# Row scales spread by TensorE, second heads pulled forward, first tokens finished first: a gated attention and feed-forward block on eight cores

## The chip, the cores and the metric

The kernel runs on all 8 cores of one Trainium2 chip. Each core takes one of the 8 sequences, 256 tokens of width 1024, and streams the whole set of feed-forward weights for itself. The cores exchange nothing. The metric is the device time in microseconds of the slowest core.

Engines are named as in the profile: PE (TensorE), DVE (VectorE), ACT (ScalarE), POOL (GpSimd), and SP, which here only issues DMAs.

## The reference

For each sequence, `x + tanh(g_x) * autocorrelation(layernorm(x), ctx, ctx)`, and then the same shape again with a quantised gated feed-forward:

```
corr = ifft(fft(q) * conj(fft(k)))             # per head and channel, 256 lags
w, idx = top_k(corr, 11); w = softmax(w)       # the 11 largest lags
out[t] = sum_i w_i * v[min(t + idx_i, 255)]
x = x + tanh(g_xattn) * out

y = layernorm(x); y = y * rsqrt(mean(y*y) + eps) * rms_weight
q, s    = round(y / s), max|y| / 127           # one scale per token
Wq, ws  = round(W / ws), max|W row| / 127      # one scale per row of Wg, Wu, Wd
gate = (q @ Wgq.T) * s * wsg.T;  up = (q @ Wuq.T) * s * wsu.T
h = silu(gate) * up
q2, s2 = round(h / s2), max|h| / 127
out = (q2 @ Wdq.T) * s2 * wsd.T
x = x + tanh(g_ffn) * out
```

Wg and Wu are 2752 x 1024, Wd is 1024 x 2752, all f32. The kernel quantises them itself, so every weight row needs its largest value before anything can be done with it.

## The kernel before

**Attention.** The 8 heads of 128 channels are worked as two halves h = 0 and 1 of 512 channels. Fourier transforms are f32 matmuls with a constant table. For each half: spectra (PE), products of queries and keys (DVE `products`), correlations (PE), the largest lags and their weights (DVE `largest`, `keep`; ACT), spectra of the weights (PE), weighted products (DVE `weighted`, POOL `key_products`, `held_products`), and `aggregate(h, t)` on PE for token tile t, 8 matmuls of 512 columns for t = 0 and 5 for t = 1. `residual(h, t)` on DVE adds it to x. After the last one the tokens are normalised (`normalised`, `mean_square`, `token_scales`), rounded by ACT, and transposed by PE (`queries(t)`).

**Weight units.** The weights come in 30 units. Unit u = 0 to 20 is 128 rows of gate and of up (1 MB), unit 21 is the last 64 rows of each (0.5 MB), units 22 to 29 are 128 rows of Wd each (1.376 MB). Each unit goes through the same stations:

1. SP loads it (`load`). There are 4 raw buffers for gate and up units, and Wd units share that room. The load of unit u waits until PE has transposed the unit that had the buffer (u - 4 for gate and up).
2. DVE takes the largest of each row (L803), the scale `ws` (L809) and its inverse `rw` (L815).
3. POOL rounds the unit in place (L541, L545).
4. PE transposes it into PSUM tiles, two per gate and up unit, three per Wd unit (L1111, L1118). There are 4 such tile slots, used in turn, so a tile waits until the one four before has been emptied.
5. ACT copies the tiles to bf16 in SBUF (L625).

**Steps.** The gate and up product is done in 22 steps, listed in `STEPS` as (token tile, pair of units). In step n, PE runs `gate_up(n)` (8 matmuls of 512 columns, L1229) into one of 4 PSUM banks given out in turn by the list `WORK`, and then transposes units up to `TURNED[n]`. DVE runs `gate(n)` (L1010), which multiplies the bank by the row scales `srow` and frees it, and then takes the largest of units up to `MAXED[n]`. ACT runs `silu(n)` and then empties the tiles of the units that PE has turned up to that step. POOL multiplies silu by up (`multiply(n)`) and then rounds units. `gate(n)` has three buffers, so from n = 3 on it waits for `multiply(n - 3)`. Every engine runs its own list in order; there is no scheduler. Tables of numbers (`Q_AFTER`, `MAXED`, `ROUNDED`, `TURNED`, `H_AFTER`) set how the lists are woven.

`Q_AFTER` is the number of units that are through all stations before the queries are turned and the steps begin.

**Row scales.** A scale lies on the partition of its weight row, but is needed along the free axis on every partition. `turn(k)` on PE transposes a group of columns of `ws`, `send_scales(k)` on ACT copies it to SBUF and writes it to DRAM, and `spread_scales(k)`, also on ACT, waits for that write and reads it back, broadcast to all partitions. Group 0 holds the first 12 units, and it must be there for `gate(0)`.

**The end.** When all steps of token tile t are done, `rounded(t)` on DVE scales and rounds the hidden values, PE transposes them (`hidden_tiles(t)`, L1244), and `down` multiplies them by Wd in five pieces (L1278): (tile 0, first 512 outputs), (1, first 512), (0, next 256), (0, last 256) and (1, next 256), (1, last 256).

## Time and profile before

| | us |
|---|---|
| median of 3 runs (lowest to highest) | 243.11 (242.47 to 246.57) |
| the profiled execution's own time | 243.25 |
| its span on the slowest core (core 7) | 241.4 |
| spans of the other cores | 225.4 to 236.6 |
| busy: PE / DVE / POOL / ACT | 185.4 / 166.1 / 114.4 / 104.7 |

The span is from the first to the last instruction on a core; 1.85 us of the time lie outside it. Times below are from the span's start on core 7. The page's slices of busy time show an engine near its limit or not, the chain that ended last shows what the end waited for, and a timeline shows which instruction an idle engine was waiting for (in square brackets, with the releaser). A busy share alone says little here, since stages with different limits follow each other.

### The profile page before, as it was taken

Reading aid. Unit: us, or ns where it says so; the run is one execution under the profiler, and the core shown is the slowest. Engines: PE = TensorE matmul, PEld = TensorE weight load, DVE = VectorE, ACT = ScalarE, POOL = GpSimd, SP = SyncE. Lnnn points to the kernel's source line nnn. Section 1 sums busy time; section 2 is a strip of 40 time slices with the busy share of each in tenths; the row PEclk is TensorE's granted clock in tenths of the full one; section 3 lists DMA queues with packets and bytes.
Section 4 is the critical chain, followed back from the end, with each engine's and each line's share of the span. In section 5 each row is a group of like instructions: output and inputs, shape, how many; then the busy total and the mean of one; then the engine's idle time right before and its main releaser. Section 6 shows DMA issues by size and latency. Waiting matters only on the chain.

```text
span 241.4 us, 3002 instructions; the slowest of 8 cores (225.4 to 241.4 us)
## 1 busy us (share of the span) xinstructions
PE 185.4 (77%) x1088; PEld 107.2 (44%) x1088; DVE 166.1 (69%) x274; ACT 104.7 (43%) x151; POOL 114.4 (47%) x101
## 2 busy tenths in 40 slices
PE   0686994998989999218599349949929779589994
PEld 0135652493544446113265134635506445435573
DVE  0679899999984999810799565668486949984113
ACT  2141566440764305802554074466536292855200
POOL 0018910779459984200398381926545643622120
PEclk9977987688888888655768756877866879979999
DMA  5997999148490502989048917891999960002012
GB/s 142 241 312 267 314 257 324 58 174 217 145 313 26 174 0 76 373 252 248 12 158 205 348 75 254 243 318 38 264 259 342 334 260 0 1 0 58 32 46 87
DMA packets 9162, 43.74 MB, mean 181 GB/s; under 512 B 1418, under 2 KB 2110, under 8 KB 5308
## 3 DMA queue, kind: packets, MB, share of 16 engines
q1 hardware_dynamic: 7904, 40.11, 51.1%
q10 hardware_dynamic: 1244, 3.44, 6.0%
q8 instruction: 9, 0.15, 0.2%
q14 instruction: 5, 0.04, 0.1%
HBM read 40.90 MB, written 1.08 MB: 174 GB/s over the span
## 4 chain that ended last, share of the span: by engine, by line
PE 31%; DMA 26%; DVE 26%; ACT 7%; SPq 4%; issue 3%; POOL 1%; ACTq 0%; DVEq 0%
DVE am L803 11%; DMA raw<-in_wgu 10%; PE work L1278 9%; PE work L1229 6%; DMA raw<-in_wgu_last 4%; PE slots L1111 4%; DMA raw<-in_wd 4%; ACT wT L625 4%; PE work L1182 3%; DMA region<-gu_scales 3%; DMA gu_scales<-turned 3%; DMA wd_scales<-turned 2%; DVE ws L809 2%; PE work L1166 2%; PE work L1175 2%
## 5 line engine op out<-in xcount | busy, mean ns | idle before, releaser
L803 DVE TENSOR_REDUCE am<-raw 128x2 f32<-128x2048 f32 (+2 forms) x28 | 67.1, 2396 | 14.2 <-DMA raw<-in_wgu 4.9
L541 POOL TENSOR_SCALAR raw<-raw,rw 128x1024 f32<-128x1024 f32 x43 | 47.6, 1120 | 37.5 <-DVE rw L815 37.5
L625 ACT ACTIVATE wT<-slots 128x1024 bf16<-128x1024 f16 (+1 forms) x49 | 46.2, 1023 | 21.2 <-PE slots L1111 16.4
L1229 PE MATMUL work<-wT,region 128*128 128x512 bf16 x160 | 49.4, 468 | 5.7 <-ACT region L625 5.7
L1111 PE MATMUL slots<-ident,raw 128*128 128x128 f16 x344 | 28.4, 249 | 5.0 <-ACT wT L625 3.0
L1111 PEld LDWEIGHTS slots<-ident,raw 128*128 128x128 f16 x344 | 25.3, 113 | 12.6 <-issue 5.4
L625 ACT ACTIVATE region<-slots 128x1024 bf16<-128x1024 f16 (+1 forms) x26 | 23.1, 960 | 16.6 <-DMA gu_scales<-turned 5.7
L1229 PEld LDWEIGHTS work<-wT,region 128*128 128x128 bf16 x160 | 17.5, 116 | 28.7 <-issue 26.1
L1010 DVE TENSOR_TENSOR const<-work,region 128x512 f32<-128x512 f32 (+1 forms) x15 | 10.0, 673 | 23.8 <-DMA region<-gu_scales 12.9
L1125 PE MATMUL work<-region,const 128*128 128x512 f32 x28 | 17.5, 773 | 9.7 <-DVE region L827 7.2
L601 POOL TENSOR_TENSOR region<-const 128x256 f32<-128x256 f32 x13 | 9.4, 725 | 28.7 <-ACT const L760 28.5
L760 ACT ACTIVATE const<-const,cols 128x256 f32<-128x256 f32 x13 | 6.6, 511 | 29.5 <-DVE const L1010 29.5
L545 POOL TENSOR_SCALAR raw<-raw,rw 128x2752 f32<-128x2752 f32 (+1 forms) x6 | 13.8, 2302 | 10.9 <-DVE rw L815 10.9
L676 ACT ACTIVATE region<-work 128x512 f32<-128x512 f32 x18 | 10.5, 597 | 19.3 <-PE work L1125 15.5
L1278 PE MATMUL work<-region 128*128 128x512 bf16 (+1 forms) x88 | 16.8, 347 | 0.2 <-ACT region L625 0.2
L1118 PE MATMUL slots<-ident,raw 128*128 128x128 f16 (+1 forms) x132 | 10.8, 242 | 6.9 <-POOL raw L545 6.7
L1125 PEld LDWEIGHTS work<-region,const 128*128 128x128 f32 x28 | 6.1, 236 | 18.4 <-DMA const<-in_const 10.9
L1062 DVE SCALAR_TENSOR_TENSOR const<-work,cols,const 128x512 f32<-128x512 f32 (+1 forms) x5 | 3.2, 644 | 16.0 <-PE work L1278 16.0
L1118 PEld LDWEIGHTS slots<-ident,raw 128*128 128x128 f16 (+1 forms) x132 | 9.3, 109 | 9.3 <-ACT region L625 8.3
L1278 PEld LDWEIGHTS work<-region 128*128 128x128 bf16 x88 | 8.7, 102 | 7.9 <-issue 3.7
L809 DVE TENSOR_SCALAR ws<-am 128x2 f32<-128x2 f32 (+1 forms) x30 | 10.6, 354 | 1.0
L617 POOL TENSOR_TENSOR xl<-xl,const 128x512 f32<-128x512 f32 x3 | 3.8, 1264 | 15.6 <-DVE const L1062 15.6
(105 smaller groups left out, 257.9 us busy)
## 6 DMA issues: line engine op xcount, KB each, us to landing
raw<-in_wgu SPq DMA_DIRECT2D x21, 1024.0 KB, 9.1
raw<-in_wd SPq DMA_DIRECT2D x6, 1376.0 KB, 9.8
region<-in_wd SPq DMA_DIRECT2D x2, 1376.0 KB, 14.2
region<-gu_scales ACTq DMA_DIRECT2D x1, 1536.0 KB, 8.3
region<-gu_scales ACTq DMA_DIRECT2D x5, 256.0 KB, 7.0
region<-in_ctx SPq DMA_DIRECT2D x2, 512.0 KB, 8.3
xl<-in_x SPq DMA_DIRECT2D x4, 256.0 KB, 7.2
region<-region SPq DMA_DIRECT2D x4, 256.0 KB, 6.1
```

The lines of the kernel that those rows point to most:

```text
L541: pool.tensor_scalar(raw_gu(u)[:, g, :], raw_gu(u)[:, g, :], rw[:, u, g:g + 1], LOW_MAGIC, ALU.mult, ALU.add).then_inc(rounded_by_pool, 1)
L545: pool.tensor_scalar(t, t, rw[:, u, 0:1], LOW_MAGIC, ALU.mult, ALU.add).then_inc(rounded_by_pool, 1)
L625: act.activation(out_ap, src, ACT.Copy, bias=-HALF_MAGIC).then_inc(slot_free, 1)
L676: act.activation(out_ap, full(act, *name), ACT.Copy).then_inc(freed(*name), 1)
L803: dve.tensor_reduce(am[:, u, 0:n], src, AX_X, ALU.max, apply_absolute_value=True).then_inc(row_max_done, 1)
L809: dve.tensor_scalar(ws[:, u:end, 0:n], am[:, u:end, 0:n], 1.0 / QMAX, 1e-8, ALU.mult, ALU.max).then_inc(row_scale_done, end - u)
L1010: dve.tensor_tensor(gs[n % GS_SLOTS][:, 0:c], bank[:, 0:c], srow[:, p % ROW_PAIRS, 0:c], ALU.mult).then_inc(freed("gu", n), 1)
L1111: mm = pe.transpose(dst[:, blk - b0, :], low(src), ident16[:, :])
L1118: mm = pe.transpose(dst[0:r, blk - b0, :], low(raw_wd(u - NI)[:, blk * P:blk * P + r]), ident16[:, :])
L1125: filled(pe.matmul(use(name, h, i), table(first, i), src[:, i, :], start=True, stop=True), name, h, i)
L1229: mm = pe.matmul(bank, x, w, start=(k == 0), stop=(k == NK - 1))
L1278: mm = pe.matmul(bank, q2[0:n, i, t * P:(t + 1) * P], weights_of[0:n, i, :], start=(i == 0), stop=(i == NI - 1))
```

## The change

- **Scales.** `turn`, `send_scales`, the two DRAM tensors and the DMAs go. `spread(p)` on PE now makes the scales of one pair of units: four f32 matmuls of 128 x 128 (three for the last pair) whose stationary operand is one column of `ws`, broadcast, and whose moving operand is the identity. `spread_scales(p)` on ACT copies the bank (128 x 512) to SBUF. Four pairs are spread before step 0, the others after steps 3, 5, 7, 9, 11, 13 and 15, and Wd's in two pieces near the end. `gate(n)` waits for that copy in place of a DMA.
- **Attention.** The correlations of the second heads come ahead of the weight spectra of the first; `aggregate(0, 1)` comes ahead of the second heads' weight spectra; fewer weight units are woven in.
- **Order of the steps.** `Q_AFTER` goes from 12 to 9. `STEPS` mixes the two token tiles earlier. The second tile's queries are transposed after step 3 in place of step 1. All steps of token tile 0 are done by step 17, and four Wd units (26 to 29) are scaled after the last step.
- **The end.** The pieces of `down` are woven with the last Wd units, and the last result pieces are re-cut.

```diff
-Q_AFTER = 12
+Q_AFTER = 9
-STEPS = ([(0, p) for p in range(6)] + [(1, 0), (1, 1), (0, 6), (1, 2), (1, 3), (0, 7), (0, 8), (1, 4), (0, 9), (1, 5),
-         (0, 10)] + [(1, p) for p in range(6, PAIRS)])
-MAXED = [13, 14, 15, 16, 17, 18, 19, 20, 21, 22, 23, 24, 25, 25, 26, 27, 27, 28, 28, 29, 30, 30]
-ROUNDED = MAXED[:-2] + [29, 30]
-TURNED = [12, 12] + MAXED[:-2]
-TURNED[-1] = 29
+STEPS = [(0, 0), (0, 1), (0, 2), (0, 3), (1, 0), (0, 4), (1, 1), (0, 5), (1, 2), (1, 3), (0, 6), (1, 4), (0, 7), (1, 5),
+         (0, 8), (1, 6), (0, 9), (0, 10), (1, 7), (1, 8), (1, 9), (1, 10)]
+MAXED = [11, 12, 13, 14, 15, 16, 17, 18, 19, 20, 21, 22, 23, 23, 24, 24, 25, 25, 26, 26, 26, 26]
+TURNED = [9, 9, 9, 10, 10, 11, 12, 13, 14, 15, 16, 17, 18, 19, 21, 22, 22, 23, 23, 24, 25, 25]
-H_AFTER = (28, 29)
+H_AFTER = (25, 26)
+Q_STEP = 3
+SPREAD_AT = {3: 4, 5: 5, 7: 6, 9: 7, 11: 8, 13: 9, 15: 10}
+SPREAD_FIRST = 4
...
-                act.activation(row, full(act, "sc", k)[0:n, 0:P], ACT.Copy).then_inc(freed("sc", k), 1)
-                wait_emptied(act, "sc", k)
-                act.dma_start(to, row).then_inc(scales_out[k], 16)
-            def spread_scales(k):
-                act.wait_ge(scales_out[k], 16)
-                act.dma_start(dst, src.partition_broadcast(P)).then_inc(rows_in[k], 16)
+            def spread_scales(p):
+                c = 3 * P if p == PAIRS - 1 else 4 * P
+                act.activation(dst[:, 0:c], full(act, "sc", p)[:, 0:c], ACT.Copy).then_inc(freed("sc", p), 1)
...
-            send_scales(0)
+            for p in range(SPREAD_FIRST):
+                spread_scales(p)
...
             for n in range(len(STEPS)):
                 silu(n)
-                if n in SENT_AT:
-                    send_scales(SENT_AT[n])
                 if n in SPREAD_AT:
                     spread_scales(SPREAD_AT[n])
                 weights(evicted(n))
...
-                dve.wait_ge(rows_in[k], 16)
+                wait_emptied(dve, "sc", p)
...
+            def spread(p):
+                pe.wait_ge(row_scale_done, columns[-1][0] + 1)
+                bank = use("sc", p)
+                for n, (u, g) in enumerate(columns):
+                    mm = pe.matmul(bank[:, n * P:(n + 1) * P], ws[:, u, g:g + 1].broadcast_to([P, P]), ident,
+                                   start=True, stop=True)
+                filled(mm, "sc", p)
...
+            for p in range(SPREAD_FIRST):
+                spread(p)
             queries(0)
-            gate_up(0)
-            gate_up(1)
-            queries(1)
-            for n in range(2, len(STEPS)):
+            for n in range(len(STEPS)):
                 gate_up(n)
+                if n == Q_STEP:
+                    queries(1)
                 weights(TURNED[n])
+                if n in SPREAD_AT:
+                    spread(SPREAD_AT[n])
...
+            weights(H_AFTER[1])
+            spread(PAIRS)
             filled(down(use("down", 0, 0), 0, 0, wdT_0), "down", 0, 0)
             hidden_tiles(1)
-            weights(UNITS)
+            weights(H_AFTER[1] + 1)
             filled(down(use("down", 1, 0), 1, 0, wdT_0), "down", 1, 0)
+            weights(UNITS - 2)
             bank = use("down", 0, 1)
             down(bank[:, 0:2 * P], 0, 4, wdT_1)
+            filled(down(use("down", 1, 1)[:, 0:2 * P], 1, 4, wdT_1), "down", 1, 1)
+            weights(UNITS)
+            spread(PAIRS + 1)
             filled(down(bank[:, 2 * P:4 * P], 0, 6, wdT_2), "down", 0, 1)
```

PE at the start of the steps, before. `slots<-ident,raw` x16 is the transpose of one unit, `slots<-ident,region` the queries, `work<-wT,region` x8 one `gate_up`, `work<-const,ws` the scales:

```order
L1111 MATMUL slots<-ident,raw 128x128 x64
L1256 MATMUL work<-const,ws 24x128
L1214 MATMUL slots<-ident,region 128x128 x8
L1229 MATMUL work<-wT,region 128x512 x16
L1214 MATMUL slots<-ident,region 128x128 x8
L1229 MATMUL work<-wT,region 128x512 x8
L1256 MATMUL work<-const,ws 4x128
L1111 MATMUL slots<-ident,raw 128x128 x16
L1229 MATMUL work<-wT,region 128x512 x8
L1111 MATMUL slots<-ident,raw 128x128 x16
```

The same place with the change (the row numbers of its file are smaller; L1084 is the transpose, L1186 the queries, L1201 `gate_up`, L1228 the scales):

```order
L1084 MATMUL slots<-ident,raw 128x128 x48
L1228 MATMUL work<-const,ws 128x128 x16
L1186 MATMUL slots<-ident,region 128x128 x8
L1201 MATMUL work<-wT,region 128x512 x32
L1186 MATMUL slots<-ident,region 128x128 x8
L1084 MATMUL slots<-ident,raw 128x128 x16
L1228 MATMUL work<-const,ws 128x128 x4
L1201 MATMUL work<-wT,region 128x512 x16
L1084 MATMUL slots<-ident,raw 128x128 x16
L1228 MATMUL work<-const,ws 128x128 x4
```

The first unit turned within the steps is unit 12 after `gate_up(2)` before, and unit 9 after `gate_up(3)` now; the next one comes a step later before (unit 13), and two steps later now (unit 10, after `gate_up(5)`).

DVE at the same place, before (`am<-raw` is the largest of a unit, `const<-work` or `gs<-work` a gate):

```order
L1010 TENSOR_TENSOR const<-work,region 128x512 x2
L803 TENSOR_REDUCE am<-raw 128x2
L809 TENSOR_SCALAR ws<-am 128x2
L815 RECIPROCAL rw<-ws 128x2
L1010 TENSOR_TENSOR gs<-work,region 128x512
L803 TENSOR_REDUCE am<-raw 128x2
```

And now:

```order
L988 TENSOR_TENSOR const<-work,region 128x512
L782 TENSOR_REDUCE am<-raw 128x2
L788 TENSOR_SCALAR ws<-am 128x2
L794 RECIPROCAL rw<-ws 128x2
L988 TENSOR_TENSOR const<-work,region 128x512
L782 TENSOR_REDUCE am<-raw 128x2
```

Before, unit 13 is the first in this piece, after gates 0 and 1; now it is unit 10, between gates 0 and 1, and from there on one unit stands between every two gates up to unit 21.

## Rows read from the trace of the kernel before

**Rows 1.** The page: span, and busy time of each engine.

```profile
span 241.4 us, 3002 instructions; the slowest of 8 cores (225.4 to 241.4 us)
PE 185.4 (77%) x1088; PEld 107.2 (44%) x1088; DVE 166.1 (69%) x274; ACT 104.7 (43%) x151; POOL 114.4 (47%) x101
```

**Rows 2.** The chain that ended last, ahead of step 0: start, us, what.

```profile
93.36 7.45 ACT wT L625 x8
...
100.92 6.99 DMA gu_scales<-turned
107.93 8.26 DMA region<-gu_scales
```

**Rows 3.** Busy time by stretch, columns PE, PEld, DVE, ACT, POOL, clock, DMA, GB/s.

```profile
103.40:116.30 12.90, 7.21 (x31) 3.11 (x30) 0.02 (x1) 2.48 (x3) 0.00 (x0) 0.57 0.77 223
116.30:160.60 44.30, 31.45 (x203) 17.47 (x201) 30.84 (x37) 20.19 (x30) 26.83 (x28) 0.72 0.64 202
160.60:217.90 57.30, 45.83 (x325) 27.08 (x326) 44.65 (x61) 32.02 (x47) 28.57 (x23) 0.79 0.52 170
217.90:241.40 23.50, 19.82 (x160) 13.24 (x158) 5.17 (x9) 5.18 (x6) 3.79 (x3) 1.00 0.17 57
```

**Rows 4.** Timeline of DVE: start, us, instruction, idle before and its releaser.

```profile
72.92 2.35 DVE L900 TENSOR_TENSOR region<-region,work 128x1024 f32<-128x1024 f32 x2 [1.25 <-PE work L1166]
...
136.70 2.29 DVE L803 TENSOR_REDUCE am<-raw 128x2 f32<-128x2048 f32 x1 [2.93 <-DMA raw<-in_wgu]
```

**Rows 5.** Timeline of PE, attention's end and the first products.

```profile
78.91 4.44 PE L1175 MATMUL work<-region,const 128*128 128x512 f32 x8
...
92.63 3.43 PE L1111 MATMUL slots<-ident,raw 128*128 128x128 f16 x48
...
109.51 5.81 PE L1229 MATMUL work<-wT,region 128*128 128x512 bf16 x16 [5.69 <-ACT region L625]
```

**Rows 6.** Timeline of PE around step 7, and of ACT: silu, its table load.

```profile
142.21 1.95 PE L1111 MATMUL slots<-ident,raw 128*128 128x128 f16 x16 [2.59 <-ACT wT L625]
143.95 3.62 PE L1229 MATMUL work<-wT,region 128*128 128x512 bf16 x8
147.37 1.26 PE L1111 MATMUL slots<-ident,raw 128*128 128x128 f16 x16
148.45 2.27 PE L1229 MATMUL work<-wT,region 128*128 128x512 bf16 x8
...
140.06 0.51 ACT L760 ACTIVATE const<-const,cols 128x256 f32<-128x256 f32 x1 [6.87 <-DVE const L1010]
...
116.93 1.28 ACT L760 ACT_TABLE_LOAD   x1
```

**Rows 7.** Loads of unit 16 (at 122.9) and unit 23 (at 155.3), alone in flight.

```profile
L465 SPq DMA_DIRECT2D raw<-in_wgu x1: 327/327/327, 122.9 to 122.9; - x1
DMA to landing us min/median/max: 4.8/4.8/4.8
...
L470 SPq DMA_DIRECT2D raw<-in_wd x1: 327/327/327, 155.3 to 155.3; - x1
DMA to landing us min/median/max: 7.5/7.5/7.5
```

**Rows 8.** Groups of instructions, shapes apart: count | busy, mean ns | idle before.

```profile
L803 DVE TENSOR_REDUCE am<-raw 128x2 f32<-128x2048 f32 x21 | 47.8, 2276 | 5.4 <-DMA raw<-in_wgu 4.9 <-DVE region L845 0.5
L676 ACT ACTIVATE region<-work 128x512 f32<-128x512 f32 x18 | 10.5, 597 | 19.3 <-PE work L1125 15.5 <-PE work L1166 2.3 <-PE work L1159 1.5
L1150 PE MATMUL work<-const,region 128*128 128x128 f32 x64 | 9.6, 320 | 0.0
L601 POOL TENSOR_TENSOR region<-const 128x256 f32<-128x256 f32 x13 | 9.4, 725 | 28.7 <-ACT const L760 28.5
```

**Rows 9.** Timeline of PE, products after the last unit's transposes.

```profile
222.56 7.62 PE L1278 MATMUL work<-region 128*128 128x512 bf16 x44 [0.17 <-ACT region L625]
230.11 2.68 PE L1278 MATMUL work<-wT,region 128*128 128x256 bf16 x22
```

More of the change, by code:

```diff
@@ L227, in program @@
         rw = sb("rw", [P, UNITS, 2])
-        turned = [sb(f"turned{k}", [24, P]) for k in range(2)]
         gs_2 = sb("gs_2", [P, 4 * P])
@@ L733, in _ @@
             held(1)
+            weights(3)
+            odd(1)
             weight_spectra(0, 0)
-            weights(3)
             weight_spectra(0, 1)
-            odd(1)
-            weights(4)
+            weights(5)
             exponents(1)
-            weights(5)
             normalise_weights(1)
@@ L1048, in _, with scale_down @@
             rounded(1)
+            def scale_down(n):
+                name, t, first, c = FINALS[n]
+                wait_emptied(dve, "sc", PAIRS + first // (4 * P))
+                if n >= 2:
+                    dve.wait_ge(added_by_pool, n - 1)
+                dve.scalar_tensor_tensor(out=o[n % 2][:, 0:c], in0=full(dve, *name)[:, 0:c], scalar=one(s2g, t),
+                                         in1=wsd_rows[:, first:first + c], op0=ALU.mult, op1=ALU.mult).then_inc(down_scaled, 1)
+                if n < 2:
+                    dve.wait_ge(down_scaled, n + 1)
+                    dve.sem_inc(freed(*name), 1)
+            dve.wait_ge(out_scale_done, NT)
+            weights(UNITS - 2)
+            scale_down(0)
+            weights(UNITS)
             u, t = UNITS - 1, raw_wd(NK - 1)[:, LAST_SPLIT:I]
@@ L1201, in _ @@
             aggregate(0, 0)
-            weights(7)
+            aggregate(0, 1)
             weight_transposes(1)
             weight_spectra(1)
-            aggregate(0, 1)
-            weights(8)
+            weights(6)
             aggregate(1, 0)
```

151 lines of the change are left out of this document (53 added, 98 removed).

## The prediction, made before the change was run

> **What bounds the kernel now.** The page comes first: no engine is full over the span; DVE, with 166.1 us busy of 241.4, is idle for 75 us, and PE's 185.4 us [rows 1] hold pipelined matmuls, so it is not at its peak either. The question is therefore who waits for whom. The chain that ended last shows one plain hole: after the copies of the last weight units (93.4 to 100.8) it runs 6.99 us through the write of the row scales to memory and 8.26 us through their broadcast back, until gate 0 at 116.3 [rows 2]. In that stretch DVE was busy for 0.02 us of 12.9 [rows 3]. After it, the table by stretch shows 44.3 us with DVE busy 30.8, then 57.3 with DVE busy 44.7: the steps are not at any engine's limit, they wait for each other. The timeline tells for what: DVE waited for a load of raw weights (2.93 us at 136.7) [rows 4], and PE's transposes waited for ACT's copies (2.59 us at 142.2) [rows 6]. So the steps are bound by the round of a weight buffer: load, largest, rounding, transpose, copy, next load. The last 23.5 us are PE's products, 19.8 busy at full clock, with DVE at 5.2 [rows 3].
>
> **Up to gate 0: a gain.** The products of the second heads were ready at 75.3 [rows 4], but PE began to aggregate them at 78.9 [rows 5], since the end of the first heads' aggregation and one unit's transposes stood between. Both now come earlier, and I put the products themselves 0.5 us earlier, since two of the nine units that DVE took ahead of them now come behind. The last aggregation ends at 88.4 in place of 92.6 [rows 5]. Units 6 to 8 then need 6 copies of 0.93 (7.45 / 8) [rows 2] from 89.0: 94.6. The 16 scale matmuls have no row. The nearest is the f32 product of 128 x 128 with two records each: 9.6 us for 32 of them, 0.30 each [rows 8], so 4.8 in all, beside those copies. The ends are nothing, if all hide, and 9.6, if the broadcast column doubled it. I take 4.8, since operands and shape are the same but for the broadcast; from 92.6 on, the last of four bank copies of 0.60 [rows 8] ends at 98.0. Rounding (an estimate: 1.1, from the 0.93 of a copy as wide), transposes 1.0 (half of 1.95 [rows 6]), copy 1.0 and a `gate_up` of 2.9 (5.81 / 2) [rows 5] give gate 0 at 104.1, **12.2 us earlier**, but with three units fewer turned. The other 35 scale matmuls, about 10 us, lie in PE's idle time; ACT pays 13 copies of 0.6 and saves 8 small ones and its DMA waits.
>
> Here the Trainium skill speaks against so large a gain: "DMA: Bandwidth & Descriptors", in the anatomy of one DMA, puts a transfer at about 2.0 us plus bytes over 436 GB/s. By that the two scale DMAs (12 KB, 1.5 MB) would, as an estimate, take 7.6 us together, and half of the gain would be gone. This trace measured 15.25 [rows 2], and that decides.
>
> **Steps 0 to 12: the price.** What the tables do to the round of a buffer matters more. Before, PE turned unit n+10 in step n, whose buffer went to unit n+14, and DVE asked for that unit after gate n+2: the load had a lead of two steps. Now PE turns unit n+5 in step n, its buffer goes to unit n+9, and DVE asks for it before gate n. The load is issued after `gate_up(n)` and needed before gate n; it is never hidden. A load alone in flight took 4.8 us [rows 7]; with its issue 4.9. Largest and two small operations are 2.6, a gate 0.7 [rows 4, 8], silu 0.5 [rows 6], a unit's copies 1.9, a spread copy 0.6, transposes of a unit 1.1 and `gate_up` 2.3 [rows 6].
>
> Two chains follow. (a) The transpose in step n needs the tile slots that ACT empties after silu(n-2): gate n-2, silu 0.5, spread 0.6 (odd steps), copies 1.9, last tile 0.6, load 4.9, largest 2.6, gate 0.7: **11.8 us for two steps**. (b) Steps 5, 7, 10 and 12 need, in `gate_up`, the unit turned a step or two before: from silu through copies 1.9, `gate_up` 2.3, transposes 1.1, load 4.9, largest 2.6, gate 0.7 it is **14.0 us**, with a spread copy 14.6.
>
> Followed on core 7: the four first `gate_up` end at 111.5. ACT stands in its list before `queries(1)`, which comes only then: transposes 1.0, copy 1.0, a table load 1.3 [rows 6], silu 0.5, POOL 0.7 [rows 8], gate 3 ends at 116.7. Gate 5: +14.6 = 131.3. Gate 6: one `gate_up` and one unit's transposes more, plus a spread, +4.5 = 135.8. Gate 7: +14.0 = 149.8. Gates 9 and 11 by chain (a): 161.6, 173.4. Gates 8 and 10: 154.4 and, by (b), 168.4. Unit 21: 168.4 + 5.8 to its load, 4.5 for 0.5 MB behind unit 22, 1.5 for the largest: **all gate and up units are scaled at 180, against 160.6 before**. So the 12.2 gained turn into 19.4 lost.
>
> **From there to the end.** Unit 23's load can go out at 186.6 (silu and copies 2.4, `gate_up` 2.3, transposes 1.1, after gate 12 at 180.7); it takes 7.5 [rows 7], the largest 3.4: 197.5. Unit 24 lands at about 200.5, unit 25 at about 206.5; with the gates between them DVE is through at 211.2. Gates 19 to 21, five group maxima, a wait for POOL and the two roundings take 11.8: 223. PE's first `down` waits for unit 25's copies until 224.8. Then, in order: 5.0; hidden tiles with copies 3.3; 5.0; unit 27 with copies 3.3; 5.3; units 28 and 29, whose 44 blocks ACT copies at 0.12 each (0.93 / 8), 5.9; 5.3. The last matmul ends at 257.9 (22 products of 256 columns are 2.68, and of 512 twice that [rows 9]); 3.4 us later, as before, the span ends: 261.3. What is really gained here is cover: before, 7.62 + 2.68 = 10.3 us of products [rows 9] followed the last unit that now lie ahead of it.
>
> **Sum** against the span of 241.4: -12.2 (gate 0), +31.6 (steps to unit 21), +0.5 (end; the cover of 10.3 is eaten by Wd units that arrive later) = 261.3. With 1.85 outside the span 263.2; I take 262, a microsecond off for `gate_up` 0 and 1 counted at the low clock. The profiled execution's 243.25 is the median (243.11) within 0.1, so both serve as base; within 2% is 238.2 to 248.0, about what a measurement of this kernel can tell from no change.
>
> **Rivals.**
> - *The lead is lost only in part* (17%). A step shorter here and there: if chain (b) bites once in place of four times, three times 3 us go, and if the scale DMAs, which no longer run, had slowed the loads before (DMA share 0.64 in the steps [rows 3]), some 5 us more in the Wd units: 262 - 14 = 248. For it: nothing but the roundness of my chain. Against it: each link is an order written in the lists.
> - *Faster* (8%): the stream keeps the pace of before. 44.3 us for units 13 to 21 (8.5, as the last is half) [rows 3] is 5.2 each; from 104.1, 11.5 such give 163.9, then 80.8 less the cover of 10.3: 234.4, with 1.85 236. The place is DVE's wait for raw weights in steps 3 to 12. I count 35 us of waits there (76 less 40 of work), where 13.5 stood before (44.3 less 30.8). It decides where they fall to about 20: then 15 go there and up to 10.3 at the end. Loads landing in half their time would do it, and 4.8 [rows 7] was the shortest.
> - *PE falls to its lower clock in the longer idle stretches* (13%). After 2.6 us of idle the transposes took 1.95 in place of 1.26 and `gate_up` 3.62 in place of 2.27 [rows 6], at a mean granted clock of 0.72 (between its levels of 1.2 and 2.4 GHz) [rows 3]. PE will idle for 10 us before `gate_up(7)` and for 2 to 5 before 10, 12 and 14. Four times 2.0 us: 270.
>   The Trainium skill, "TensorE: Matmul & The Clock Gate", in its part on the HAM clock gate, holds the throttled clock for the default that activity lifts; by that rule this rival would be the rule, not the exception, and the trace's row agrees.
> - *The scales don't pay in the way said*: if the broadcast column is slow (0.6 each) gate 0 comes 5 us later, which chain (a) passes on: 267. It is in the upper part of the range.
>
> **Numbers.** My own case has 62%: 262, from 253 to 269: the scale matmuls hidden (3 less) or doubled (4.8 more), six loads in series a little slower (3 more), and the steps on cores with a higher clock (6 less). Slower by over 2%: 62 + 13 + 5 (the slow half of the first rival) = 80%. Within 2%: 12%. Faster: 8%. The range of 8 in 10 reaches from 245, into the first rival, to 271.
>
> **What would show it.** Gate 0 near 104; if it is later than 110, the scales or attention are mis-sized. DVE's waits for `raw<-in_wgu` of 4 to 10 us in steps 4 to 10, with SP issuing loads 4 to 14 us apart and each landing in about 5. PE idle for about 10 us before `gate_up(7)`, released by ACT's copies. The last of units 0 to 21 at 175 to 185. The prediction is wrong if these loads are issued in pairs ahead of need, or DVE's idle time between gate 3 and unit 21 is under 20 us.

## The result, and the profile after

The changed kernel took 277.34 us (median of 4 runs, 275.49 to 280.91) against 243.03 us (242.47 to 246.57) for the kernel before on the same chip: a ratio of 1.140, interval 1.120 to 1.161. A second chip gave 274.61 against 242.50, ratio 1.1375 (1.1152 to 1.1597). The forecast was 262 us, with 245 to 271 as its range. The sign was right. The size was not: 34 us slower, where 19 had been worked out. In some executions the cores of one die, or a pair of them, run at a lower clock and take some per cent longer, so below a ratio with its interval stands only where enough undisturbed executions of both kernels are there, and medians elsewhere.

The page of the changed kernel, core 7 (the slowest; the profiled execution took 275.49 us). The slices cut the span into 40 of 6.8 us each; the groups are count | busy, mean ns | idle before.

```profile
span 273.7 us, 3186 instructions; the slowest of 8 cores (266.3 to 273.7 us)
PE 200.0 (73%) x1182; PEld 121.5 (44%) x1182; DVE 164.6 (60%) x273; ACT 109.4 (40%) x156; POOL 116.0 (42%) x102
...
PE   0669737989979969959119468385973995998875
...
DVE  1678979399794883942640444466428496987002
...
PEclk9999995998868875877757757757585789599998
...
L782 DVE TENSOR_REDUCE am<-raw 128x2 f32<-128x2048 f32 (+2 forms) x28 | 67.2, 2399 | 50.1 <-DMA raw<-in_wgu 38.3
...
L1201 PE MATMUL work<-wT,region 128*128 128x512 bf16 x160 | 52.9, 497 | 26.1 <-ACT wT L622 24.8
```

DVE's work is as before, 164.6 us for 166.1 [rows 1]. What grew is its idle time: 109 us for 75. The largest of a weight unit waited 38.3 us for loads of gate and up units, where it had waited 4.9 in all [rows 8]. The slices show where: from the 18th to the 30th DVE is never above 6 tenths; over the whole stretch from gate 0 to unit 21 it is busy 49% of the time (39.91 of 81.70 us, below), where it had been at 70% [rows 3].

Busy time by stretch, from gate 0 to unit 21, from there to the second rounding, and from there to the end. Columns PE, PEld, DVE, ACT, POOL, clock, DMA share, GB/s.

```profile
106.90:188.60 81.70, 53.91 (x320) 31.85 (x318) 39.91 (x50) 25.23 (x35) 32.56 (x34) 0.69 0.37 127
188.60:234.90 46.30, 33.66 (x241) 22.28 (x242) 29.97 (x45) 25.73 (x37) 18.45 (x17) 0.73 0.53 185
234.90:273.70 38.80, 31.17 (x255) 20.63 (x253) 18.02 (x21) 15.08 (x19) 14.14 (x8) 0.94 0.17 62
```

The first row has no engine over two thirds busy, and the DMA engines at 0.37, down from 0.64 [rows 3]. Nothing is at a limit; everything waits in turn. DVE's timeline tells for what. In brackets: the idle time before, and its releaser.

```profile
106.92 0.69 DVE L988 TENSOR_TENSOR const<-work,region 128x512 f32<-128x512 f32 x1 [5.33 <-PE work L1201]
...
121.28 2.29 DVE L782 TENSOR_REDUCE am<-raw 128x2 f32<-128x2048 f32 x1 [2.41 <-DMA raw<-in_wgu]
...
132.61 2.29 DVE L782 TENSOR_REDUCE am<-raw 128x2 f32<-128x2048 f32 x1 [7.94 <-DMA raw<-in_wgu]
...
153.13 2.29 DVE L782 TENSOR_REDUCE am<-raw 128x2 f32<-128x2048 f32 x1 [12.84 <-DMA raw<-in_wgu]
...
155.76 0.69 DVE L988 TENSOR_TENSOR const<-work,region 128x512 f32<-128x512 f32 x1
...
165.87 2.29 DVE L782 TENSOR_REDUCE am<-raw 128x2 f32<-128x2048 f32 x1 [4.99 <-DMA raw<-in_wgu]
...
187.06 1.22 DVE L782 TENSOR_REDUCE am<-raw 128x1 f32<-128x1024 f32 x1 [3.25 <-DMA raw<-in_wgu_last]
...
203.66 3.02 DVE L782 TENSOR_REDUCE am<-raw 128x1 f32<-128x2752 f32 x1 [6.42 <-DMA raw<-in_wd]
```

One whole round can be read off between gate 6 and gate 7, as four engines hand it on. ACT, then PE, then the load that PE's transposes release:

```profile
140.32 0.51 ACT L741 ACTIVATE const<-const,cols 128x256 f32<-128x256 f32 x1 [1.53 <-DVE const L988]
140.74 1.92 ACT L622 ACTIVATE wT<-slots 128x1024 bf16<-128x1024 f16 x2
```

```profile
142.80 3.48 PE L1201 MATMUL work<-wT,region 128*128 128x512 bf16 x8 [12.02 <-ACT wT L622]
146.11 1.23 PE L1084 MATMUL slots<-ident,raw 128*128 128x128 f16 x16
...
148.30 2.28 PE L1201 MATMUL work<-wT,region 128*128 128x512 bf16 x8
```

```profile
L460 SPq DMA_DIRECT2D raw<-in_wgu x1: 328/328/328, 147.4 to 147.4; - x1
...
DMA to landing us min/median/max: 5.7/5.7/5.7
```

Gate 6 ends at 140.3, silu and two copies last until 142.7, `gate_up` and the transposes until 147.4. In that instant the load goes out; it lands at 153.1, where DVE has stood for 12.84 us, and gate 7 ends at 156.5. That is the prediction's chain (b), link by link. It was priced at 14.0 us and took 16.2: `gate_up` 3.48 for 2.3, the load 5.7 for 4.9.

### The profile page after: what moved, and what is told of

Its sections match the earlier page's. It is cut to its first block, busy times and chain, and to the rows that moved or that the text cites. A ratio compares the mean times of both kernels' runs of the same rounds, so it can differ in the third digit from the quotient of the medians.

```text
span 273.7 us, 3186 instructions; the slowest of 8 cores (266.3 to 273.7 us)
## 1 busy us (share of the span) xinstructions
PE 200.0 (73%) x1182; PEld 121.5 (44%) x1182; DVE 164.6 (60%) x273; ACT 109.4 (40%) x156; POOL 116.0 (42%) x102
## 4 chain that ended last, share of the span: by engine, by line
PE 45%; DMA 17%; ACT 16%; DVE 14%; issue 5%; POOL 1%; SPq 1%; ACTq 0%; DVEq 0%; POOLq 0%
PE work L1201 12%; PE work L1251 8%; ACT wT L622 7%; DMA raw<-in_wgu 6%; DVE am L782 6%; ACT region L622 5%; DMA region<-region 4%; PE work L1123 3%; PE work L1148 3%; PE slots L1084 3%; PE work L1155 3%; PE work L1139 3%; PE work L1151 3%; DMA xl<-in_x 3%; DMA raw<-in_wd 2%
## 5 line engine op out<-in xcount | busy, mean ns | idle before, releaser
L782 DVE TENSOR_REDUCE am<-raw 128x2 f32<-128x2048 f32 (+2 forms) x28 | 67.2, 2399 | 50.1 <-DMA raw<-in_wgu 38.3
L1201 PE MATMUL work<-wT,region 128*128 128x512 bf16 x160 | 52.9, 497 | 26.1 <-ACT wT L622 24.8
L1201 PEld LDWEIGHTS work<-wT,region 128*128 128x128 bf16 x160 | 18.3, 119 | 52.6 <-issue 52.4
L1084 PE MATMUL slots<-ident,raw 128*128 128x128 f16 x344 | 27.4, 245 | 8.9 <-ACT wT L622 6.2
L1084 PEld LDWEIGHTS slots<-ident,raw 128*128 128x128 f16 x344 | 25.1, 112 | 17.9 <-ACT wT L622 7.7
L1098 PE MATMUL work<-region,const 128*128 128x512 f32 x28 | 16.6, 735 | 11.1 <-DVE region L806 7.0
L535 POOL TENSOR_SCALAR raw<-raw,rw 128x2752 f32<-128x2752 f32 (+1 forms) x6 | 14.8, 2469 | 16.7 <-DVE rw L794 16.7
L1228 PE MATMUL work<-const,ws 128*128 128x128 f32 x102 | 17.4, 331 | 0.0
L591 POOL TENSOR_TENSOR region<-const 128x256 f32<-128x256 f32 x14 | 10.1, 725 | 16.7 <-ACT const L741 16.7
L1228 PEld LDWEIGHTS work<-const,ws 128*128 128x128 f32 x102 | 15.6, 237 | 0.2
L1123 PE MATMUL work<-const,region 128*128 128x128 f32 x64 | 9.7, 324 | 5.8 <-DVEq L827 5.8
L1123 PEld LDWEIGHTS work<-const,region 128*128 128x128 f32 x64 | 9.4, 238 | 6.6 <-DVE region L824 6.6
```

What stands on the lines that cost most here:

```text
L535: pool.tensor_scalar(t, t, rw[:, u, 0:1], LOW_MAGIC, ALU.mult, ALU.add).then_inc(rounded_by_pool, 1)
L591: pool.tensor_tensor(hid[:, t, c0:c1].rearrange("p (u c) -> p u c", u=2), v[:, :, 0, :], v[:, :, 1, :], ALU.mult).then_inc(hidden_done, 1)
L782: dve.tensor_reduce(am[:, u, 0:n], src, AX_X, ALU.max, apply_absolute_value=True).then_inc(row_max_done, 1)
L1084: mm = pe.transpose(dst[:, blk - b0, :], low(src), ident16[:, :])
L1098: filled(pe.matmul(use(name, h, i), table(first, i), src[:, i, :], start=True, stop=True), name, h, i)
L1123: mm = pe.matmul(bank[:, n, :], PT[:, kind, eo, n * P:(n + 1) * P], table(C_INV, 2 * kind + eo), start=(kind == 0), stop=(kind == 1))
```

## The experiments

Each kernel ran beside the kernel before on the same chip. A core can run at a full or at a lower clock; the part on the clock shows how the two are told apart, and "cores of like clock" means cores of the same one. In `TURNED`, unit "n+5" means that PE turns unit n+5 in step n.

### The lead of the loads

**Queries after step 1 alone** (`Q_STEP = 3` to `1`).

> The changed kernel with the second queries turned after step 1 in place of step 3, and nothing else. ACT stands in its list before them for 10.2 us. Theory 1: silu of the first steps starts 5 us earlier, but unit 9 is still turned after step 3, so only gate 3 and what follows the copies of unit 9 move: 272 to 277 us, at most 5 less than the changed kernel's 277. If ACT's wait for the queries were the cause, 20 us or more would go.

275.29 us, ratio 1.113 (1.0877 to 1.1384). Most of the 34 us is still there, as expected: ACT's 10.2 us in front of the second queries are not what costs the time.

**A longer lead.** Unit n+6, n+7 or n+8 in step n, with `Q_STEP = 1` as well. A unit is then turned one, two or three steps sooner, and its buffer is loaded as much sooner:

```diff
-TURNED = [9, 9, 9, 10, 10, 11, 12, 13, 14, 15, 16, 17, 18, 19, 21, 22, 22, 23, 23, 24, 25, 25]
+TURNED = [9, 9, 9, 10, 11, 12, 13, 14, 15, 16, 17, 18, 19, 20, 21, 22, 22, 23, 23, 24, 25, 25]      # n+6, e_lead1
+TURNED = [9, 9, 10, 11, 12, 13, 14, 15, 16, 17, 18, 19, 20, 21, 22, 22, 23, 23, 24, 24, 25, 25]    # n+7, e_lead2
+TURNED = [9, 10, 11, 12, 13, 14, 15, 16, 17, 18, 19, 20, 21, 22, 23, 23, 24, 24, 25, 25, 25, 25]   # n+8, e_turned
```

> The changed kernel with the second queries after step 1 (275.3 us so far) and units turned one step earlier than there: unit n+6 in step n in place of n+5. Theory 1 (a round of a weight buffer, divided by the steps it may span, is the pace): the round of some 13 us that spanned two steps now spans three, and the chain through gate_up's own unit goes from one step to two; the pace falls from 6.3 to about 4.5 us per unit over eight or nine units: 256 to 262 us. If only the last step of lead mattered (all or nothing), it would stay above 270.

> As the run with one step of lead more, but two: unit n+7 in step n. Theory 1: the round spans four steps, 3.3 us each, which is less than PE's own work of 3.7 to 4 us per step; so the time is that of the run with three steps (235.2 us) or a little over it, 236 to 244. If the lead goes on paying by the same amount per step, it lies halfway between the other two, 245 to 250.

> The changed kernel with one table moved: units are turned as soon as POOL has rounded them (unit n+8 in step n in place of unit n+5), and the second queries are turned after step 1 in place of step 3, so that this can begin. Theory 1 (the loads have lost their lead over DVE): the load of a unit is issued three steps earlier than in the changed kernel, DVE's waits for raw weights between gate 0 and unit 21 fall from 37 us to under 15, and the time to about 240 us, 233 to 250. Theory 2 (it is the scale matmuls and PE's lower clock): the time stays above 262. Theory 3 (the order of the steps and the late Wd units cost it): the stretch up to unit 21 gets shorter by under 10 us and the end stays as long.

Unit n+6: 237.18 us, ratio 0.986 (0.979 to 0.992). Unit n+7: **222.02 us, ratio 0.922 (0.914 to 0.930)**, faster than both kernels. Unit n+8: 235.24 us beside 244.43. One step more of lead took off nearly 40 us. The ranges of the expectations for n+6 and n+7, 256 to 262 and 236 to 244 us, were both too high. A part of the drop is the clock of the cores; by cores of like clock it is some 33 us (the part on the clock). In the groups of DVE, first n+6, then n+7, then n+8:

```profile
L782 DVE TENSOR_REDUCE am<-raw 128x2 f32<-128x2048 f32 x21 | 47.9, 2280 | 15.7 <-DMA raw<-in_wgu 15.0 <-DVE region L824 0.5 <-DVE region L879 0.2
```

```profile
L782 DVE TENSOR_REDUCE am<-raw 128x2 f32<-128x2048 f32 x21 | 47.8, 2278 | 4.4 <-DMA raw<-in_wgu 3.7 <-DVE region L824 0.5 <-DVE region L879 0.2
...
raw<-in_wgu SPq DMA_DIRECT2D x21, 1024.0 KB, 6.9
```

```profile
L782 DVE TENSOR_REDUCE am<-raw 128x2 f32<-128x2048 f32 x21 | 47.8, 2276 | 3.5 <-DMA raw<-in_wgu 2.7 <-DVE region L824 0.5 <-DVE region L879 0.2
...
L988 DVE TENSOR_TENSOR const<-work,region 128x512 f32<-128x512 f32 x14 | 9.7, 692 | 10.7 <-PE work L1201 10.6
```

The waits for raw weights fall from 38.3 to 15.0, 3.7 and 2.7 us. The loads themselves are no faster (median 6.9 us for n+7, 6.7 in the changed kernel): they are only issued in time. The tables move a second wait with the first: PE's idle time ahead of `gate_up` falls from 26.1 us to 5.1 with n+6 and 1.2 with n+7, since a unit turned sooner is also copied sooner. Both waits are links of the prediction's chains; these runs do not part them. With n+7 DVE runs nearly gapless, and units and gates follow at 3.23 us:

```profile
130.58 0.69 DVE L988 TENSOR_TENSOR const<-work,region 128x512 f32<-128x512 f32 x1
131.19 2.27 DVE L782 TENSOR_REDUCE am<-raw 128x2 f32<-128x2048 f32 x1
133.81 0.69 DVE L988 TENSOR_TENSOR gs<-work,region 128x512 f32<-128x512 f32 x1
...
145.84 1.22 DVE L782 TENSOR_REDUCE am<-raw 128x1 f32<-128x1024 f32 x1
```

Unit 21 is taken at 145.8, where the changed kernel needs until 187.1. With n+8 the gates wait 10.6 us for PE instead (3.6 with n+7): a unit's transposes now stand ahead of a `gate_up` that does not need them, and they waited 2.2 us for POOL's rounding, where it was 0.6.

The second and the third (n+7 and n+8) were run again on one chip:

> The change with unit n+7 turned in step n and the queries after step 1, again, as the base for the next two on this chip. Both theories expect a ratio of about 0.92 to the kernel before (222 us of 241).

> The change with unit n+8 turned in step n, beside the lead of n+7 on the same chip. Theory (the lead only has to cover a load and a largest; beyond that a gate_up waits behind transposes that wait for a unit not yet rounded): it is slower than unit n+7, about 232 us against 222, and the granted clock on both is the same. Rival (the 235 us measured earlier came from the lower clock of two cores in that execution): within 1.5 per cent of unit n+7 here, 220 to 226 us.

231.25 us (223.97 to 232.03) and 234.03 us (227.72 to 236.72), beside 240.49. The medians come near each other, for a reason that the part on the clock shows; by cores of like clock n+8 is 4 to 5 us slower (221.9 for 217.4, and 231.9 for 228.4), and on a core of clock 0.924 the gates again waited 12.1 us for PE. So both had a share in the 13 us between the first medians: the over-long lead costs some 4 or 5, the clock the rest.

### The scales

**Scales by TensorE alone, on the kernel before** (attention, steps and 12 units as before; six pairs ahead of step 0).

```diff
+SPREAD_AT = {2: 6, 4: 7, 6: 8, 8: 9, 10: 10, 15: 11}
+SPREAD_FIRST = 6
...
-            send_scales(0)
+            for p in range(SPREAD_FIRST):
+                spread_scales(p)
```

> The kernel before with only the scales moved to TensorE: all tables, the order of attention and of the end stay as before, six pairs are spread ahead of step 0. Theory 1: the hole of 12.9 us before gate 0 shrinks by the 15.3 us of the two DMAs, less 24 scale matmuls (7.2 us, partly beside ACT's copies) and six bank copies (3.6): 6 to 10 us gained, 232 to 238 us. Theory 2: if the scale matmuls cost as much as they save, 241 to 246.

235.88 us (228.58 to 238.90) beside 244.43. Gate 0 came at 104.8 to 112.1 on the eight profiled cores, against 110.6 to 117.6 in the kernel before, some 5 us sooner on cores of either clock. By itself this part is a gain of about 8 us by the slowest cores, with no new wait for loads (DVE 1.7 us). By cores of like clock it is 5 us at the lower clock (four cores only) and 14 at the full one; why the two differ so much was not looked into.

**One scale matmul in place of four** from pair 4 on, in the changed kernel, and in the kernel with n+8. Three of four columns of scales are left out there.

```diff
-                for n, (u, g) in enumerate(columns):
+                for n, (u, g) in enumerate(columns[:1] if p >= SPREAD_FIRST else columns):
```

> The changed kernel with one scale matmul for each pair in place of four from pair 4 on (the scales of the other rows are then not computed, so its output is not the reference's): 25 of 51 scale matmuls less, some 8 us of PE. Theory 1: they lie in PE's idle time, except where one stands between a transpose and a gate_up on the chain: 273 to 277 us. Theory 2 (scale matmuls cost it): 8 us or more go, 269 or less. If the chip's clock were pulled down by their work, more still.

> The kernel whose units are turned as soon as rounded (235.2 us) with one scale matmul per pair in place of four from pair 4 on (the other scales are not computed, so the output is not the reference's). Theory: the 25 matmuls cost nothing in the changed kernel since PE waited there, but here PE is busy for 45.4 of 47.6 us in the steps, so their 8 us come out of the time in full as far as PE is the bound: 228 to 231 us. If DVE or the loads bound the steps, 234 to 236.

278.36 us (ratio 1.143) in the first, no gain: the scale matmuls within the steps cost nothing, PE is idle there. 226.29 us (ratio 0.9405, 0.935 to 0.946) in the second, on another chip than the 235.24. That looks like 9 us for matmuls of some 10 us. But 38 of its 40 core spans had the full clock, and their median, 221.7 us, stands against 222.6 and 221.9 for like cores of the kernel with all its scale matmuls. They cost under 1 us there too; the rest of the 9 us was the clock.

**Scales of pairs 5 to 10 through memory again**, in the kernel with n+7.

```diff
+            def send_scales(p):
...
+                act.activation(row, full(act, "sc", p)[0:4, 0:P], ACT.Copy).then_inc(freed("sc", p), 1)
+                wait_emptied(act, "sc", p)
+                act.dma_start(gu_scales[2 * p:2 * p + 2].rearrange("u g p -> (u g) p"), row).then_inc(scales_out[p], 16)
+            def broadcast_scales(p):
...
+                act.wait_ge(scales_out[p], 16)
...
+                act.dma_start(srow[:, p % ROW_PAIRS, :], src.partition_broadcast(P)).then_inc(rows_in[p], 16)
```

> The kernel with units n+7 turned in step n (222.0 us, the fastest so far, 0.922 of the kernel before), with the scales of pairs 5 to 10 sent through memory again, two steps and more ahead of need, and those of pairs 0 to 4 and of Wd by TensorE. Theory: TensorE's scales pay only where the round trip through memory stands on the chain, ahead of step 0; later they take 1.1 us of a busy PE per pair. Six pairs less, 23 matmuls, 6 us: 216 to 219 us, 0.90 to 0.91 of the kernel before. Rival: the broadcasts slow the loads or ACT waits for the writes to land, and it comes out at 222 or more.

247.79 us, ratio 1.0245 (1.0114 to 1.0376), against 222 to 231 without; by cores of like clock 240.7 for 217.2, and 244.2 for 228.0. That these DMAs would be covered, as expected, was wrong. Groups of DVE, and the issues with KB each and median us to landing:

```profile
L1013 DVE TENSOR_TENSOR const<-work,region 128x512 f32<-128x512 f32 x14 | 9.7, 690 | 23.2 <-DMA region<-gu_scales 15.8 <-PE work L1226 7.4
L1013 DVE TENSOR_TENSOR gs<-work,region 128x512 f32<-128x512 f32 x6 | 4.1, 689 | 5.0 <-DMA region<-gu_scales 5.0
...
raw<-in_wgu SPq DMA_DIRECT2D x21, 1024.0 KB, 9.5
region<-gu_scales ACTq DMA_DIRECT2D x6, 256.0 KB, 9.9
```

The gates waited 20.8 us for broadcasts of 9.9 us each, and the weight loads beside them went from 6.9 to 9.5 us. The kernel before shows the same pair of numbers, 7.0 for the small broadcasts and 9.1 for the loads. With the scales alone moved to TensorE the loads took 7.6. So moving the scales has a second use that the prediction only touched: the loads get faster.

### Attention

**The re-order alone, on the kernel before** (order of the calls and of the PSUM banks as in the change, still 12 units ahead of step 0), and, the other way round, **the old order in the kernel with n+7**. Two places of the first, on DVE and on PE:

```diff
-            weights(7)
+            weights(5)
+            correlations(1)
             weighted(0)
-            correlations(1)
...
             aggregate(0, 0)
+            aggregate(0, 1)
             weight_transposes(1)
             weight_spectra(1)
-            aggregate(0, 1)
```

> The kernel before with only attention re-ordered as in the change (correlations of the second heads ahead of the first heads' weight spectra, the first heads' second aggregation ahead of the second heads' weight spectra, weight units re-woven, 12 units still ahead of step 0), scales still through memory. The prediction had the last aggregation end 4.3 us earlier by this; the trace of the changed kernel has it 0.9 earlier. By the prediction's term: 236 to 238 us where the kernel before has 241 to 244. By the trace: 240 to 243, no difference that can be told.

> Unit n+7 turned in step n, but with the attention in the order of the kernel before on all engines (weight spectra of the first heads ahead of the correlations of the second; aggregate(0, 1) behind the second heads' spectra), with the nine units of the change spread over it. Theory (the re-order of attention gains nothing, as it gained nothing alone on the kernel before): within 1.5 per cent of the same kernel with the new order, 219 to 225 us. Rival (the re-order gives the 4 us that the prediction counted, and they can only be seen once the steps do not eat them): 226 us or more.

Alone it took 247.75 us (244.58 to 248.69) beside 242.50, where 236 to 243 had been expected: nothing gained, rather 5 us lost, and 3 by cores of like clock (236.7 for 234.1, and 241.1 for 237.9). DVE waits longer, not shorter, for the second heads' spectra, and they come 6.9 us later than in [rows 4]:

```profile
79.83 2.35 DVE L899 TENSOR_TENSOR region<-region,work 128x1024 f32<-128x1024 f32 x2 [3.68 <-PE work L1166]
...
120.75 1.29 DVE L1010 TENSOR_TENSOR const<-work,region 128x512 f32<-128x512 f32 x2 [12.30 <-DMA region<-gu_scales]
```

With nine units ahead of step 0 it does pay. The old order took 231.37 us and the new one 231.25, but by cores of the full clock the medians are 223.7 (26 cores) and 217.4 (20). The last aggregation of core 5 in PE's timeline, with the new order:

```profile
84.63 1.02 PE L1156 MATMUL work<-region,const 128*128 128x512 f32 x2
```

and with the old:

```profile
91.30 1.02 PE L1156 MATMUL work<-region,const 128*128 128x512 f32 x2
```

On cores 2 to 5 it starts at 84.6 to 88.5 against 90.8 to 91.4, and gate 0 at 99.5 to 103.3 against 105.8 to 107.4. So the rival of the last expectation holds, though not by its number, which both kernels met at 231: once fewer units are woven in, the new order is worth 5 to 6 us over the old one. That is not yet the prediction's term, which counts against the kernel before.

### The clock

**The changed kernel with dummy products** of the queries in PE's idle time ahead of six `gate_up`, into the bank that `gate_up` then overwrites. Nothing is left out. Run on two chips, the second time beside the changed kernel itself:

```diff
                 bank = use("gu", n)
+                for _ in range({5: 12, 7: 48, 10: 4, 12: 20, 14: 14, 17: 24}.get(n, 0)):
+                    pe.matmul(bank, qT[:, 0, 0:P], qT[:, 0:2, :].rearrange("p k l -> p (k l)"), start=True, stop=True)
```

> The changed kernel with idle work for PE: before gate_up of steps 5, 7, 10, 12, 14 and 17, products of the queries with themselves (12, 48, 4, 20, 14 and 24 of 512 columns) go to the bank that gate_up overwrites next, while it waits for ACT's copies. Nothing else moves. If PE's lower clock after its idle stretches is on the chain, as the third rival of the prediction has it, six gate_ups fall from 3.5 to 2.3 us and the transposes behind them by 0.2 to 0.7: 268 to 271 us in place of 277. If the clock only follows and costs nothing, or the fill delays what it fills: 276 to 280.

> The changed kernel once more, as the one that the other three runs of this call are compared with on the same chip, since PE's granted clock differed between the chips so far (0.80 in the mean of its cores in one, 0.94 of the later kernels in another). Each theory: 1.11 to 1.15 times the kernel before. If the chip's own clock made a large part of the loss, well under 1.10.

> The changed kernel with idle work for PE ahead of six gate_ups, as before, now beside the changed kernel on the same chip. If the lower clock after PE's idle stretches is on the chain, it is 7 to 10 us faster than that (six gate_ups of 1.2 to 1.5 us less and what follows them); if the earlier difference came from the chip, within 2 us of it.

270.22 us (263.09 to 271.34) and 271.62 us (266.19 to 277.84). Beside the changed kernel's 274.61 on the same chip the second is 3 us faster, where 7 to 10 had been expected; the 7 us of the first are a difference between two chips. PE's timeline, at the place where the changed kernel shows 3.48 after 12.02 us of idle:

```profile
134.66 1.90 PE L1203 MATMUL work<-wT,region 128*128 128x512 bf16 x8 [1.06 <-ACT wT L622]
138.24 1.89 PE L1203 MATMUL work<-wT,region 128*128 128x512 bf16 x8
```

The six `gate_up` after idle time lose about 1.2 us each on core 7 of the changed kernel, and with PE kept at work they don't. But 1.89 is also less than the 2.27 of a dense stretch [rows 6]. The same `gate_up` thus has three lengths: 1.89, 2.27, and 3.44 to 3.57 after idle. Which of the first two holds differs between cores of one execution. Spans and mean granted clock of the kernel with n+7, run again:

```profile
core 0: 227.9 us, clock 0.826
core 1: 226.9 us, clock 0.825
core 2: 216.4 us, clock 0.952
core 3: 220.8 us, clock 0.946
core 4: 219.7 us, clock 0.945
core 5: 214.9 us, clock 0.949
core 6: 230.2 us, clock 0.817
core 7: 229.2 us, clock 0.829
```

In PE's timeline of core 5 and of core 6:

```profile
102.26 1.89 PE L1201 MATMUL work<-wT,region 128*128 128x512 bf16 x8
```

```profile
111.18 2.27 PE L1201 MATMUL work<-wT,region 128*128 128x512 bf16 x8
```

and by stretch, core 5, then core 6:

```profile
104.00:145.00 41.00, 37.45 (x331) 24.84 (x330) 38.64 (x47) 28.21 (x40) 33.89 (x36) 1.00 0.84 276
```

```profile
104.00:145.00 41.00, 40.07 (x274) 24.66 (x275) 33.32 (x39) 24.37 (x34) 26.27 (x28) 0.77 0.61 215
```

Same program, same execution, the same kind of dense stretch: a granted clock of 1.00 on one core and 0.77 on the other, 331 matmul records for 274, and 15 us between the spans. The 0.77 still holds a stretch of less clock at its start; from 111 us on, with PE busy all but 0.25 us, core 6 has 0.81:

```profile
111.00:145.00 34.00, 33.75 (x256) 22.14 (x254) 30.61 (x38) 22.80 (x32) 26.27 (x28) 0.81 0.68 237
```

1.89 / 2.27 is 0.83. So this is a value between the two levels of 1.2 and 2.4 GHz, on a PE that had no idle time. The Trainium skill, "TensorE: Matmul & The Clock Gate", in its part on the clock gate, warns of a peak-current limit that takes all-core kernels to 13/16 of full clock, which is 0.81; the trace agrees with such a third level. The page has it fall on a whole die at a time. Here it fell on pairs of cores: 0 and 1 low, 2 and 3 high on one die.

The mean clock of a core mixes this limit with what follows idle time, and the two have to be told apart before cores are compared. The changed kernel, run again, had cores of mean clock 0.80 and of 0.88 in one execution. PE's timeline of its core 0 (0.801), then of core 2 (0.883):

```profile
148.82 2.28 PE L1201 MATMUL work<-wT,region 128*128 128x512 bf16 x8
```

```profile
142.02 1.89 PE L1201 MATMUL work<-wT,region 128*128 128x512 bf16 x8
```

Core 2 ran its dense stretches at full clock, and 0.88 is what is left after the slow `gate_up` that follow idle time (3.57 us there too). In the kernel with n+7, where PE is hardly idle, the same full clock shows as 0.92 or more. So the line is drawn here at 0.86, and "full" stands for what lies above it. By cores, over all runs of each kernel (number of cores: median span in us; the few from 0.84 to 0.86 are left out):

| kernel | clock 0.86 or more ("full") | clock under 0.84 |
|---|---|---|
| the change, and `e_q1`, `e_fewer` (128 core spans) | 39: 265.6 | 80: 271.1 |
| with dummy products (64) | 42: 256.8 | 9: 268.5 |
| unit n+6 (32) | 30: 231.0 | 1: 236.1 |
| unit n+7 (64) | 50: 217.2 | 12: 228.0 |
| unit n+8, first and second chip | 28: 222.6, 22: 221.9 | 16: 232.4, 10: 231.9 |
| unit n+7, old attention order (32) | 26: 223.7 | 6: 231.1 |
| before, on the chip of n+7 first and second | 54: 233.2, 48: 233.4 | 2: 235.6, 8: 240.2 |
| before, on the chip of `e_q1` and `e_scales` | 36: 234.0 | 20: 238.4 |
| scales alone (40) | 28: 220.4 | 4: 233.6 |

The lower clock costs 7 to 13 us a span in the kernels with n+7 and n+8, with dummy products and with the scales alone, and 2 to 7 us in the change and the kernel before. Since the time is that of the slowest core, one pair of cores with it sets the result. Which pair it falls on, and in which execution, stays open.

By cores of like clock the main result stands: the change is 31 to 33 us slower than the kernel before on the chip where both were run again (265.6 for 234.1 at full clock, 271.1 for 237.9 at the lower one), and core 7, the slowest of both first profiles, had 2.27 us in its dense stretches in both. The clock limit is not what made the 34 us. The step from n+5 to n+6 is worth 33 us at full clock (264.3 for `e_q1`, 231.0), the next one 14. And the dummy products are worth 9 us at full clock, where a `gate_up` after idle loses 1.7 us, and 3 us at the lower one.

## Why the prediction was wrong

The forecast followed core 7 step by step, and its end is 12.4 us early: 261.3 predicted for the span, 273.7 measured. The other 3 us are the distance from the profiled execution to the median (1.9) and the microsecond that I took off. The last column is what was missed since the row above.

| us on core 7 | predicted | measured | missed here |
|---|---|---|---|
| gate 0 | 104.1 | 106.9 | +2.8 |
| gate 3 ends | 116.7 | 118.9 | -0.6 |
| gate 5 | 131.3 | 135.9 | +2.4 |
| gate 6 | 135.8 | 140.3 | -0.1 |
| gate 7 | 149.8 | 156.5 | +2.2 |
| gate 9 | 161.6 | 169.2 | +0.9 |
| gate 11 | 173.4 | 182.7 | +1.7 |
| unit 21 scaled | 180 | 188.6 | -0.7 |
| second rounding done | 223 | 235 | +3.4 |
| last matmul | 257.9 | 270.3 | +0.4 |

- **The mechanism was right.** "The load is issued after `gate_up(n)` and needed before gate n; it is never hidden." The round above shows it, and the lead runs confirm it: at n+6 and n+7 the waits went, and the time with them. DVE's waits for `raw<-in_wgu` lay between 1 and 13 us in steps 4 to 12 (4 to 10 foretold), PE idled for 12.02 us before `gate_up(7)` (about 10 foretold), unit 21 came at 188.6 (a little beyond 175 to 185).
- **The failed step is the size of the links in chains (a) and (b)**, the term "Steps 0 to 12". `gate_up` stood in chain (b) with 2.3 us, the value of a PE at work; in steps 5, 7, 10 and 12 it took 3.45, 3.48, 3.44 and 3.57. That is 1.2 us four times. The load stood with 4.9, from the shortest rows [rows 7]; eight loads there took 5.0 to 6.5, with a median of 5.8. The chains were 17.0, 16.2, 12.7 and 13.5 us long, for 14.6, 14.0, 11.8 and 11.8. The term missed by 5.8 us, some 3 us less than those links add up to, since other links overlapped.
- **The rival of PE's low clock after idle time should not have been a rival** with 13%. The prediction itself foretold the idle of 10 us before `gate_up(7)`, and [rows 6] showed what follows an idle time. Its event was certain within my own case; only its price was over-stated (2.0 each, where 1.2 were measured, with the transposes behind three of the four at 1.2 to 1.4, as with PE at work, and 1.8 behind the fourth). Added to the sum it would have given about 267.
- **Gate 0** was 2.8 us later. The scale matmuls took 4.51 us for 4.8 foretold, the four bank copies 2.2 for 2.4. But the last aggregation ended at 91.9 in place of 88.4. The order did what was said: PE now stood ready and waited 1.58 us for the second heads' products. They were late, at 76.5 in place of 74.8: on core 7 DVE lost 1.73 us at 41.1 waiting for a DMA of attention, and 1.41 at 74.2 waiting for PE. And the first matmuls behind that idle time took 5.77 us at a granted clock of 0.60 to 0.65, for 4.44 at 0.81 in the kernel before, which is the same effect of idle time on the clock, in a place that the prediction did not price:

```profile
76.66 5.77 PE L1148 MATMUL work<-region,const 128*128 128x512 f32 x8 [1.58 <-DVE region L879]
```

  So the 4.2 us counted for the aggregation were 0.9 on core 7 and 1.9 on core 6, the two cores that had the lower clock in both profiles. The first `gate_up` then began at 103.3 and gate 0 followed 3.6 us later, for 2.9.
- **The Wd part** was 3.4 us longer than worked out, in pieces: 0.9 up to unit 23, whose load stood behind another `gate_up` after idle (3.57 for 2.3), 0.9 up to unit 25, and 1.6 in the gates and roundings behind it, where DVE waited 2.25 us for POOL. The loads took 6.0 to 11.5 us for 7.5. No run took this apart.
- **The range** held three microseconds for slower loads and nothing for `gate_up`. The two links that repeat were both taken from the most favourable row of their kind, loads alone and PE at work, so they missed in the same direction four times.
- **The end** held: 35.3 us from the second rounding to the last matmul for 34.9, and 3.4 from there to the end of the span. The cover was there, as foretold, and the late Wd units ate it.
- **The rival "faster"** was real in the form of its condition. It said that it decides where DVE's waits in the steps fall from 35 us to about 20. In the changed kernel they were 42 between gate 0 and unit 21 (81.70 less 39.91). With n+6 they were 15 and the time 237, with n+7 under 2 and 222 to 231. But it looked for this in faster loads, and what did it was the lead.

The three parts of the change thus have opposite worth. The scales by TensorE are a gain (about 8 us alone), the attention re-order 5 to 6 us over the old order with nine units ahead, and what turned the whole into a loss of 34 us is one row of numbers that lets PE turn each unit two steps too late.

## What to carry to other kernels

For every ring of buffers write down in which step a buffer is freed and in which its next content is needed; the distance must cover a load, here 5.0 to 9.5 us, and the stations ahead of it, or the whole pipeline runs at the sum of its stages. Where a forecast says that an engine will idle, price the links of the chain from rows that follow an idle time, and loads from their median and not the shortest. And compare kernels by cores of like clock before giving a cause to 10 us: two differences between medians here, of 9 and of 13 us, were mostly the clock. Tell the clock of a core by the length of one known group in a dense stretch (1.89 or 2.27 us here), since its mean clock also falls with idle time.

## What was not expected of the hardware

- `gate_up` (8 matmuls of 512 columns) took 1.89, 2.27 or 3.44 to 3.57 us, by the granted clock. The 2.27 was seen at a granted clock of 0.81 in a stretch where PE was busy 99% of the time (33.75 of 34.00 us).
- The clock fell on pairs of cores. In 56 of the 57 executions with both kinds, cores 0 and 1, 2 and 3, 4 and 5, 6 and 7 agreed within 0.04.
- 128 core spans of the change and its close relatives never had a mean clock over 0.89, although four traced cores among them ran their dense stretches at 1.89 us, the full clock. With dummy products in the idle times the full clock shows as 0.93 to 0.96 on 40 of 64.
- Six broadcasts of 256 KB took 9.9 us each and stretched the 1 MB loads beside them from 6.9 to 9.5 us.
  The Trainium skill, "DMA: Bandwidth & Descriptors", in the anatomy of one DMA, gives about 2.0 us plus bytes over 436 GB/s for a transfer that GpSimd issues; by that, as an estimate, 2.6 and 4.4 us. Here SP and ACT issue them, in the prediction's case too; the shortest load took 4.8, and the measurement decides.
